# Attention values written straight into block form, and a new order of work, in a four-block conditioned transformer kernel

## The diff under test

Values are projected by sequence: for each sequence two 64-column tiles of TensorE, one for each half of the heads, write the output into the partitions where the block form wants it, and two ScalarE copies per group put it into `vB` without transfers; `vT` and `place_v` go. The selector products use 8 copies of each sequence's row for 4, so 128 rows for 64. The first weight chunk is loaded, rounded and subtracted in two halves, and the first norm of group 0 in two halves of tokens. The orders on SyncE's queue, ScalarE, VectorE, GpSimd and TensorE are new; the cut below has SyncE's, and of the others the stretches around the start, the attention and the end.

```diff
-COPIES = 4
+COPIES = 8
 SEQ_ROWS = 2 * NB * COPIES
-WARM = 8
...
-                def place_v(g):
-
-                    sp.wait_ge(v_taken, g + 1)
-                    sp.wait_ge(zero_ready, (g + 1) * 3)
-                    for bp in range(2):
-                        for hp in range(2):
-                            dst = vB[g][hp * L:(hp + 1) * L].rearrange("p (a e) h n -> p a e h n", e=2)[:, :, bp, hp]
-                            src = vT[g][bp * L:(bp + 1) * L].rearrange("p a (h n) -> p a h n", h=2)[:, :, hp]
-                            sp.dma_start(dst, src).then_inc(v_put[g], 16)
...
                 load_small()
                 load_gain()
                 load_up_weights(1)
+                load_condition()
                 load_up_weights(2)
                 store_biases()
-                load_condition()
                 load_rows()
+                load_up_weights(3)
                 load_biases()
-                load_up_weights(3)
                 load_down0()
-                load_ff(0)
-                load_qkvo()
                 load_gen(0)
                 load_gen(1)
+                load_qkvo()
                 load_out()
-                load_ff(1)
                 load_gen(2)
+                load_ff(0)
                 load_gen(3)
-                flush(0)
                 load_gen(4)
                 load_gen(5)
+                flush(0)
+                flush(1)
+                load_ff(1)
                 load_gen(6)
-                flush(1)
                 load_gen(7)
-                load_ff(2)
-                place_v(0)
                 load_gen(8)
-                load_ff(3)
                 flush(2)
                 load_gen(9)
                 load_gen(10)
-                place_v(1)
                 flush(3)
+                load_gen(11)
+                load_ff(2)
                 flush(4)
-                load_gen(11)
-                load_base()
+                load_ff(3)
                 load_gen(12)
                 load_gen(13)
                 load_gen(14)
                 load_gen(15)
                 flush(5)
+                load_base()
+                flush(6)
                 load_down()
-                flush(6)
                 flush(7)
                 load_up()
...
-                def load_first_weights():
-                    act.dma_start(up_raw[:, 0], upT[0]).then_inc(up_in[0], 16)
+                def load_first_weights(k):
+                    act.dma_start(up_raw[:, 0, k], upT[0][:, k]).then_inc(up_first[k], 16)
+                def round_first(k):
+                    act.wait_ge(up_first[k], 16)
+                    round_weights(up_raw[:, 0, k], up_hi[:, 0, k], up_hi_ready)
                 def round_up(i):
...
-                    nc.scalar.activation(n_hi[g][:], n_f[g][:], ACT.Copy).then_inc(hi_ready, 1)
+                    at = slice(0 if nth(kind, g) else P, GT)
+                    nc.scalar.activation(n_hi[g][:, :, at], n_f[g][:, :, at], ACT.Copy).then_inc(hi_ready, 1)
                 def gelu(g, c, i):
...
-                def v_part(g):
+                def v_part(g, hp):
                     act.wait_ge(proj, (g + 1) * 3)
-                    nc.scalar.activation(vT[g][:].rearrange("p a (h j d) -> p (a h) j d", h=2, j=8),
-                                         q_bank[g][:].rearrange("p (a h d j) -> p (a h) j d", a=PAIRS, h=2, j=8), ACT.Copy).then_inc(v_taken, 1)
+                    act.wait_ge(zero_ready, (g + 1) * 3)
+                    at = span(hp, L)
+                    nc.scalar.activation(vB[g][at, :, hp].rearrange("p b (j d) -> p b j d", j=8),
+                                         q_bank[g][at].rearrange("p (b d j) -> p b j d", b=GB, j=8), ACT.Copy).then_inc(v_taken, 1)
                 def turned_max(g):
...
-                load_first_weights()
+                load_first_weights(0)
                 load_x(0)
+                load_first_weights(1)
                 load_x(1)
-                round_up(0)
+                round_first(0)
+                round_first(1)
+                take_x(0)
...
                     nc.vector.tensor_tensor(lo, raw, hi.bitcast(F32), ALU.subtract).then_inc(lo_sem, 1)
+                def rest_of_first(k):
+                    rest_of(up_raw[:, 0, k], up_hi[:, 0, k], up_lo[:, 0, k], k, up_hi_ready, up_lo_ready)
                 def rest_of_up(i):
-                    rest_of(up_raw[:, i], up_hi[:, i], up_lo[:, i], i, up_hi_ready, up_lo_ready)
+                    rest_of(up_raw[:, i], up_hi[:, i], up_lo[:, i], i + 1, up_hi_ready, up_lo_ready)
...
-                def gain_in(g):
+                def gain_of(g, at, ready):
                     dve.wait_ge(x_in[g], 16)
                     dve.wait_ge(cv_ready, 1)
-                    nc.vector.tensor_tensor(per_seq(n_f[g][:]), per_seq(xT_in[g][:]), over_tokens(cv[:, C_SCALE0, :, seqs(g)]),
-                                            ALU.mult).then_inc(nf_ready, 1)
+                    by_seq = lambda tile: tile[:, :, at.start * L:at.stop * L].rearrange("p h (b t) -> p h b t", t=L)
+                    seq = slice(g * GB + at.start, g * GB + at.stop)
+                    nc.vector.tensor_tensor(by_seq(n_f[g]), by_seq(xT_in[g]), over_tokens(cv[:, C_SCALE0, :, seq]), ALU.mult).then_inc(ready, 1)
+                def gain_first():
+                    gain_of(0, slice(0, 2), nf_first)
+                def gain_in(g):
+                    gain_of(g, slice(0 if g else 2, GB), nf_ready)
                 def gain(kind, g):
...
+                    dve.wait_ge(hi_first, 1)
+                    nc.vector.tensor_tensor(n_lo[0][:, :, 0:P], n_f[0][:, :, 0:P], n_hi[0][:, :, 0:P].bitcast(F32), ALU.subtract).then_inc(lo_first, 1)
                 def norm_low(n, g):
                     dve.wait_ge(hi_ready, n + 1)
-                    nc.vector.tensor_tensor(n_lo[g][:], n_f[g][:], n_hi[g][:].bitcast(F32), ALU.subtract).then_inc(lo_ready, 1)
+                    at = slice(0 if n else P, GT)
+                    nc.vector.tensor_tensor(n_lo[g][:, :, at], n_f[g][:, :, at], n_hi[g][:, :, at].bitcast(F32), ALU.subtract).then_inc(lo_ready, 1)
                 def gated(g, c, i):
...
                 constants()
-                rest_of_up(0)
+                rest_of_first(0)
+                rest_of_first(1)
+                take_gain()
+                take_biases()
+                gain_in(0)
+                gain_first()
+                norm_low_first()
+                norm_low(0,0)
                 pick_sequences()
-                take_gain()
-                gain_in(0)
-                take_biases()
-                gain_in(1)
-                norm_low(0,0)
                 root_in()
                 rest_of_up(1)
...
                     n = (g * UP_CHUNKS + c) * 2 + i
-                    if c == 0 and i == 0:
+                    if n == 0:
+                        pe.wait_ge(lo_first, 1)
+                    elif n == 1 or c == 0 and i == 0:
                         pe.wait_ge(lo_ready, g + 1)
-                    if g == 0 and i == 0:
-                        pe.wait_ge(up_lo_ready, c + 1)
+                    if g == 0 and i == 0 and c:
+                        pe.wait_ge(up_lo_ready, c + 2)
                     if n >= HIDDEN_RING:
                         pe.wait_ge(h_ready, n - HIDDEN_RING + 1)
                     for k in range(HALVES):
+                        if n == 0:
+                            pe.wait_ge(up_lo_ready, k + 1)
                         w_hi, w_lo = (up_[:, c, k].rearrange("p a n -> p (a n)") for up_ in (up_hi, up_lo))
                         mm = product(score[:, n % HIDDEN_RING, :], n_hi[g][:, k, span(i, P)], n_lo[g][:, k, span(i, P)], w_hi, w_lo, k == 0, k == HALVES - 1)
...
                     if g:
-                        pe.wait_ge(v_taken, g)
+                        pe.wait_ge(v_taken, 2 * g)
                     project_features(g, 1, k_bank[g])
                 def project_v(g):
                     pe.wait_ge(q_taken, g + 1)
-                    for a in range(PAIRS):
+                    for b in range(GB):
                         for k in range(HALVES):
-                            mm = nc.tensor.matmul(q_bank[g][:, span(a, D)], n_f[g][:, k, span(a, P)], qkvo[:, 2, k], start=(k == 0), stop=(k == HALVES - 1))
+                            for hp in range(2):
+                                mm = nc.tensor.matmul(q_bank[g][span(hp, L), span(b, P)], n_f[g][:, k, span(b, L)], qkvo[:, 2, k, span(hp, P)],
+                                                      start=(k == 0), stop=(k == HALVES - 1))
                     mm.then_inc(proj, 1)
...
                         pe.wait_ge(sexp, 2 * (g + 1))
-                        pe.wait_ge(v_put[g], 64)
+                        pe.wait_ge(v_taken, 2 * (g + 1))
                     if g == 0:
                         if pair == 0:
                             pe.wait_ge(k_taken, 4)
                         else:
-                            pe.wait_ge(v_taken, 2)
```

(228 more changed lines are left out.)

17 lines of the change are left out of this document (8 added, 9 removed).

## What the kernel has to compute

```python
# x [64, 64, 256], cond [64, 64]
# block 0: quantized feed-forward
h = x * ((cond @ norm_w.T + 1)[:, None] * rsqrt(mean(x * x) + 1e-6))
val, gate = split(h @ up_w.T, 2)                 # up_w [2048, 256]
x = act_quant(val * gelu(gate)) @ weight_quant(down_w).T + x
# block 1: attention (16 heads of 16) and swiglu, both with adaptive norms
n = gamma * rmsnorm(x) + beta                    # gamma, beta, alpha from cond
q, k, v = split(n @ W_q.T), split(n @ W_k.T), split(n @ W_v.T)
x = x + a_alpha * (softmax(q @ k.T / 4) @ v) @ W_o.T
n = gamma2 * rmsnorm(x) + beta2
x = x + f_alpha * ((silu(n @ gate_w.T) * (n @ hidden_w.T)) @ out_w.T + out_b)
# block 2: adapter whose weights are generated for each sequence from cond
Wd_b, Wu_b = Wd + 0.1 * (cond @ Wdd.T + bdd), Wu + 0.1 * (cond @ Wdu.T + bdu)
x = x + relu(x @ Wd_b.T + bd) @ Wu_b.T + bu
# block 3: layernorm with a shift tanh(cond @ lin_w.T + lin_b)
```

## Where the time went without the edit

| | us |
|---|---|
| median of 3 runs | 154.54 (153.94 to 157.63) |
| the profiled execution | 154.51 |
| its span, slowest core (core 2) | 152.7 |
| spans of the other cores | 147.3 to 152.6 |
| TensorE busy | 138.2 (90%) |
| VectorE, ScalarE, GpSimd busy | 91.8, 81.0, 27.2 |

### One profiled run, no edit

One profiled execution on the slowest core, in us unless ns is written; L12 is line 12 of the kernel. 1 busy time (PEld: TensorE's weight loads), 2 busy tenths in 40 slices (PEclk: granted clock), 3 DMA queues, 4 the chain that ended last, 5 costly groups with the idle time before them and its releaser, 6 DMA issues.

```text
span 152.7 us, 3244 instructions; the slowest of 8 cores (147.3 to 152.7 us)
## 1 busy us (share of the span) xinstructions
PE 138.2 (90%) x1247; PEld 106.8 (70%) x1247; DVE 91.8 (60%) x228; ACT 81.0 (53%) x163; POOL 27.2 (18%) x28
## 2 busy tenths in 40 slices
PE   7379998999999999999399998998999999999950
PEld 7359685667666568669294666974797799988830
DVE  0088656898985466610024657296446449998973
ACT  3169448746388967666405667655443442430610
POOL 1200031000000000794003220399530000000000
PEclk9955999999999999999959999999999999999998
DMA  3974599999562989989972895999998139200011
GB/s 74 248 270 116 137 308 356 345 324 350 176 249 71 294 260 242 314 192 303 268 245 58 303 368 92 291 409 352 303 318 230 27 68 217 38 0 4 0 69 69
DMA packets 12407, 31.89 MB, mean 209 GB/s; under 512 B 1380, under 2 KB 7400, under 8 KB 9960
## 3 DMA queue, kind: packets, MB, share of 16 engines
q1 hardware_dynamic: 11960, 30.64, 65.5%
q10 hardware_dynamic: 432, 1.05, 2.6%
HBM read 28.54 MB, written 2.62 MB: 204 GB/s over the span
## 4 chain that ended last, share of the span: by engine, by line
PE 66%; DMA 17%; DVE 5%; SPq 4%; issue 3%; ACT 3%; DVEq 0%
PE score L1324 11%; DMA up_raw<-in_upT 10%; PE score L1326 9%; PE score L1325 9%; PE gen_bank L1427 9%; DMA gin<-in_genW 7%; PE r L1460 5%; PE score L1454 2%; PE r L1550 2%; PE r L1484 2%; PE r L1440 2%; PE r L1370 2%; SPq L331 2%; PE r L1636 2%; DVE up_lo L864 2%
## 5 line engine op out<-in xcount | busy, mean ns | idle before, releaser
L621 ACT ACTIVATE gout<-gen_bank 128x512 f32<-128x512 f32 x16 | 9.5, 595 | 17.4 <-PE gen_bank L1427 17.3
L1324 PE MATMUL score<-n_hi,ff_hi 128*128 128x256 f32 x64 | 18.6, 291 | 0.0
L1325 PE MATMUL score<-n_lo,ff_hi 128*128 128x256 f32 x64 | 17.9, 280 | 0.0
L1326 PE MATMUL score<-n_hi,ff_lo 128*128 128x256 f32 x64 | 17.9, 280 | 0.0
L1427 PE MATMUL gen_bank<-gin,gen_cond 128*32 128x512 f32 x128 | 17.0, 604 | 0.9 <-DMA gin<-in_genW 0.7
L435 POOL TENSOR_TENSOR ff_lo<-ff_raw,ff_hi 128x1024 fp32r<-128x1024 f32 x4 | 9.6, 2418 | 44.4 <-ACT ff_hi L502 44.4
L1324 PE MATMUL score<-up_hi,n_hi 128*128 128x512 f32 x32 | 13.8, 433 | 0.7 <-DVE up_lo L864 0.7
L1324 PEld LDWEIGHTS score<-n_hi,ff_hi 128*128 128x128 f32 x64 | 12.0, 188 | 2.6 <-issue 1.7
L1092 DVE TENSOR_TENSOR f_lo<-f_h,f_hi 128x256 fp32r<-128x256 f32 x16 | 10.1, 642 | 5.5 <-ACT f_hi L678 5.5
L1325 PE MATMUL score<-up_lo,n_hi 128*128 128x512 f32 x32 | 12.8, 400 | 0.0
L1326 PE MATMUL score<-up_hi,n_lo 128*128 128x512 f32 x32 | 12.6, 393 | 0.0
(11 more groups left out here) (188 smaller groups left out, 314.8 us busy)
## 6 DMA issues: line engine op xcount, KB each, us to landing
gin<-in_genW SPq DMA_DIRECT2D x16, 1024.0 KB, 8.4
ff_raw<-in_ffT SPq DMA_DIRECT2D x4, 512.0 KB, 11.8
generated<-gout SPq DMA_DIRECT2D x32, 64.0 KB, 4.3
up_raw<-in_upT SPq DMA_DIRECT2D x3, 512.0 KB, 8.2
down_raw<-in_downT SPq DMA_DIRECT2D x1, 1024.0 KB, 12.7
qkvo<-in_qkvoT SPq DMA_DIRECT2D x1, 1024.0 KB, 14.1
out_raw<-in_outT SPq DMA_DIRECT2D x1, 1024.0 KB, 20.3
wd<-generated SPq DMA_DIRECT2D x2, 512.0 KB, 8.2
```

Source lines behind the costliest of these rows:

```text
L621: nc.scalar.activation(gout[:, f % 2, t % FLUSH], gen_bank[:], ACT.Copy).then_inc(gen_taken, 1)
L1324: nc.tensor.matmul(out_, w_hi, a_hi, start=start, stop=False, skip_group_check=quiet)
L1325: nc.tensor.matmul(out_, w_hi, a_lo, start=False, stop=False, skip_group_check=quiet)
L1326: return nc.tensor.matmul(out_, w_lo, a_hi, start=False, stop=stop, skip_group_check=quiet)
```

## Expected

TensorE was taken to set the time, busy 138.2 of 152.7 us. About 4.0 us from the transfers on the slowest core and up to 2.7 on core 4 gave a 3 to 4 us gain: 151.0 us, between 148.6 and 154.0.

## Measured

Change in run time: -3.5%.

The changed kernel takes 147.94 us (147.78 to 149.29) where the kernel before takes 154.24 (152.32 to 157.63) over all the executions of both: a ratio of 0.9651, with a 95% interval of 0.9537 to 0.9765, or about 5.4 us. The profiled execution took 147.81 us.

A forecast was written before the change was run, and what follows sets the result against it.

The forecast's parts named there:

- faster by over 2%: Whole kernel: the likeliest of three outcomes, chance 0.60, beside 0.33 for within 2% and 0.07 for slower.
- The wider selector is free: Selector matmuls on TensorE: going from 64 to 128 rows was said to cost no time.
- The transfers caused the gap, about 4.0 us on this core: First weighing, slowest core: removing value transfers saves 2.55 us idle and 1.42 us of slow matmuls.
- The new transfer order brings the condition weights and the up chunks forward, up to 2.7 us: Core 4's TensorE waits: 1.9 us for condition weights and 0.8 us for an up chunk could go.
- The generator waits may stay or grow: Core 4's 2.5 us wait for generator tiles may stay or grow, because TensorE reaches the tiles sooner.
- The value projection costs no more: Value projection on TensorE: if its tiles overlap, eight half-width pairs take about 1.7 to 2.4 us per group.
- At the start I expect nothing: Kernel start: nine filler matmuls for six and a later root cancel the halves' saving, and may cost 0.5 us.

## Looking back

### Why the prediction's direction was right and its account only half

**The outcome.** The change made the kernel faster by 3.5%, 5.4 us. Two things made it, and neither is the removal of the value transfers. With only the selector's matmuls widened from 64 to 128 rows, the kernel took 0.9856 of its time before (0.9761 to 0.9952), about 2.2 us, the largest part that one edit gave. The new orders with the halves of the first chunk and norm give the rest, about 3.3 us: with wide selector and block-form values but old orders the ratio was 0.9868, with everything 0.9651. Of the 3.0 us that they gave in the mean span of the cores, 1.4 lie in the first block, where TensorE's waits, most of them for weights, went from 2.0 to 0.1 us. Another 0.7 lie between the two output projections of attention, where the waits for generator tiles went, and 0.8 behind them, for a reason left open below. The block-form values alone gave 0.9967 (0.9925 to 1.001), which can't be told from nothing.

**Forecast of time.** I said 151.0 us, 148.6 to 154.0, against 154.54 before. The ratio puts the changed kernel at 149.1 us on that scale, inside the range; the raw median of 147.94 lies just below it. The side, faster by over 2%, was the likeliest of the three. The gain was forecast at 3.5 us and came to 5.4. That the two are near is in part luck: the term of 4.0 us, for the transfers, gave almost nothing, and one priced at nothing gave 2.2.

**"The wider selector is free" was wrong, and it was the largest miss.** The prediction gave no reason for it. The columns don't change, but a 64-row matmul holds up its neighbours. A visit to the 64-row form between 128-row matmuls cost TensorE 0.40 us more (1.31 us for 0.91 over the same instructions), and the kernel before makes six visits on the core shown, the changed one five; that makes an estimate of 2.4 and 2.0 us. This agrees with the 2.2 us measured with the selector alone, and with the 1.8 us that were lost when the changed kernel got the narrow one back. The Trainium skill, "TensorEngine Tiling (Array Packing)", section Key Properties, says that a change of the tiling mode, and not only of the tile, drains TensorE. The trace agrees in where the time stands, at the step into the form and in the two steps back; a drain as such is not to be seen in it.

**"The transfers caused the gap, about 4.0 us on this core" was right for the core, wrong in how it was read, and worth little.** The gap is the 2.55 us that TensorE was idle before the first weighing on the slowest core, with the slow weighing of 3.62 us behind it. Both were gone there after the change (2.22 us and no idle time), and over the attention that core gained 3.7 us, from 27.6 to 23.9. With the zeroing moved forward and the transfers kept, one core was still idle for 2.27 us. The reading was off in two places. The transfers do not follow the copy that ends at 74.3 us, which is the second group's: those that the weighing waits for were issued from 68.7 to 70.7 us, behind the zeroing, and the last landed at about 76.2. On each of the five cores with such a gap the weighing began as the last transfer landed. And the second group's value projection stood between the exponentials and the weighing already; of the two only the generator step is new there. The step that failed is the one from this core to the kernel. With only the values put into block form the kernel took 0.9967, and its slowest core still spanned 152.8 us, held by its input (2.4 us), by an up chunk (2.1 us) and by generator tiles (1.4 us). The mean span of the cores stayed at 149.9. The 4.0 us were right for a core and a stage, and were no term of the maximum over cores. Nor do block-form values keep the clock up by themselves: in the changed kernel with the selector back at 64 rows one core was idle for 1.52 us elsewhere in the attention, then ran at a granted clock of 0.52 and took 27.3 us for that stretch.

**"The new transfer order brings the condition weights and the up chunks forward, up to 2.7 us" was right in kind and too large.** With the old transfer order put back into the changed kernel the first block grew by 1.0 us in the mean of cores, and in it waits of up to 1.7 us for an up chunk and up to 1.0 us for condition weights were back, 1.2 us in the mean for 0.1.

**"The generator waits may stay or grow" was wrong.** TensorE's waits for generator tiles were up to 2.5 us on a core and are gone, on every core. The transfer order isn't why: with the old one in the changed kernel no core waited over 0.3 us for a generator tile. That leaves the new order on the compute engines, which puts the late generator steps behind more products. The stretch between the two output projections of attention fell to 20.0 us on nearly every core, from up to 21.0.

**"The value projection costs no more" held within its range, and was not quite free.** Sixteen matmuls on pairs of 64-column tiles take 1.90 us per group, for 1.73 before, inside the forecast of 1.7 to 2.4. With the values changed alone every core also waited 0.4 us for a value copy, and no core passed the attention in under 24.1 us, where three without a gap had taken 23.3 to 23.6. This is why that kernel gained so little on average. Tiles that take their matmuls in parallel are also what the Trainium skill, "TensorEngine Tiling (Array Packing)", section Key Properties, states. The trace agrees with these 1.90 us: one after another the tiles would take twice 1.73, about 3.5 us, by an estimate from the projection before.

**"At the start I expect nothing" was not contradicted, and not tested.** The first hidden product began at 12.75 us in the mean of cores before and at 12.39 after, and both depend on when a core's input lands (the product began between 9.9 and 14.3 us). The five kernels with the old start had means of 12.34 to 12.75 us and the three with the new one 12.03 to 12.39, so a gain of some tenths can't be told from this scatter. The halves were not tried alone.

**Left open.** The stretch after the second output projection is 0.8 us shorter than the shortest of before (48.2 for 49.0 us) with the same matmuls. It depends neither on the selector, the values nor the transfer order, since with each of these changed alone, or put back alone, the shortest core kept the length that belongs to its compute order (49.0 us with the old one, 48.2 with the new). The new order groups the last small products, so that TensorE returns to the large ones less often. That this is the reason is argued, not shown.

### What to carry to other kernels

Count the changes of form between neighbouring TensorE instructions, not only their columns: a small matmul with half the rows among full ones costs more than it computes, and filling the rows with copies can be cheaper. On several cores, list the waits of every core before pricing one: a gap on the slowest is worth only the distance to the next core, unless the same edit helps that one too. Cut the timelines at steps that both kernels share, since stages show on all cores what noisy total times can't separate.

### What the runs showed of the hardware that was not expected

Four matmuls that go in 0.91 us with 128 rows throughout took 1.31 us when the middle two had 64, at a granted clock of 1.00.

Behind 2.00, 2.27 and 2.55 us idle the 64 matmuls of the first weighing took 2.95, 3.17 and 3.62 us on the three cores that had such a gap in the kernels with transfers, the last at a granted clock of 0.53. Behind gaps of up to 1.45 us they took 2.07 us on the other cores. With the selector undone in the changed kernel, TensorE was idle for 1.52 us, worked for 1.9 us at a granted clock of 1.00, and only then ran for 3.6 us at 0.52.

Which core gets its input late differs from run to run: the first hidden product began between 9.9 and 14.4 us on the eight cores, and hardly any core kept its place between kernels (core 2 at 13.7 us before and 9.9 after, core 1 at 11.2 before and 13.9 with the wide selector alone). Much of the distance between cores in one execution, 4.2 us after the change, is this.
